# One tile of every probe split by columns between VectorE and ScalarE, and one ScalarE copy moved behind the last probe

## The chip, the cores and the metric

The program runs on one core of one Trainium2 chip. The metric is the device time of one execution in microseconds. Three runs of the kernel before gave 778.98, 779.17 and 779.84 us, median 779.17 us; the execution that was profiled took 779.45 us.

## The reference, cut to what matters

The reference is a stack of four graph layers on 1354 rows of 256 features with one 1354x1354 adjacency matrix. The change lies in the third layer. There, twice, a row of attention logits is turned into a sparse softmax: only the largest entries that together hold 90% of the row's mass are kept.

```
logits = Q @ W2 @ K.T / TAU
idx = jnp.argsort(-logits, axis=1)
csum = jnp.cumsum(jax.nn.softmax(vals, axis=1), axis=1)
k_i = jnp.sum(csum < P_NUC, axis=1) + 1
...
for s in range(STEPS):
    A = _adj_from_feats(Xa, W1, W2, W3)
    Xf = Rf @ Xf
    Xb = Rb @ Xb
    Xa = A @ Xa
    Z = Z + (Xf @ U1[s] + Xb @ U2[s] + Xa @ U3[s])
```

The kernel does not sort. In the second step it looks for each row's threshold by a search: a probe computes, for a trial threshold, the mass of all entries at or above it, and the bracket around the threshold is narrowed.

## The kernel before, in words

The 1354 rows stand as 11 tiles of 128 rows (the last has 74), each 1354 columns wide, in `probs`. The stages of the second step that matter here run side by side on the engines:

**VectorE** runs `search` (nine probes, n = 0 to 8, each through `narrow` and `mass_shared`), then `gather_candidates` (11 tiles, each one comparison and eight `max` instructions), `close_in` (small probes on 64 candidates a row), and then `settle_search`, which calls `recheck`: a tenth pass n = 9 through `mass_shared` with the threshold that was found. After that, for each tile, `scan_ties`, `mark_kept` on VectorE, and a multiplication on GpSimd (line 478) make the kept weights, which TensorE turns and multiplies.

In `mass_shared` (lines 1406 to 1423) VectorE writes the negated limits of the tiles that ScalarE takes (line 1409), which signals `probe_ready`. It then goes through the first tiles itself (line 1413, one instruction a tile: compare, multiply, sum), does the `add_back` steps that `ADD_AT` lists, waits for `share_ready`, and puts ScalarE's sums together (lines 1420 and 1422). The small instructions of `update` and `choose` (lines 1435 to 1464) make the next probe's limit. `link` makes the engine wait for the instruction just issued, `lag` for the one before it.

**ScalarE** runs `share_mass` (line 1034 on) for the last four tiles of a pass, in n = 2 and n = 3 for the last three (`SHARED`): a Relu with the limit as bias and a sum (line 1041), then a Sign with a sum (line 1043). Between the probes its queue holds copies for TensorE, at fixed places: `take_neighbours` behind n = 1, `take_gu` of tiles 0 to 5 behind n = 2 and of 6 to 10 ahead of n = 3 (lines 1108, 1109), and `take_back` (lines 1114, 1117) at the places that `BACK_AT` lists, tiles 0 and 1 behind n = 5, 2 behind n = 6, 3 and 4 behind n = 7, 5 behind n = 8, and 6 to 10 behind that, ahead of `share_mass(9)`.

**TensorE** meanwhile computes the neighbours' sums, `sx_times_u`, and then walks 11 row tiles (`walk_back`, `attended_before`), which end in two PSUM banks a tile. ScalarE's `take_back(t)` copies from both, then VectorE's `add_back(t)` (lines 1401, 1404) adds from both, and only then may TensorE write these banks again for tile t + 4. VectorE's `add_back` steps stand in n = 6 (tiles 0, 1), n = 7 (2), n = 8 (3), n = 9 (10), in the gathering of candidates (4 to 7, `ADD_IN_WINDOW`), and behind `close_in` (8, 9).

**GpSimd** adds a bias to 11 tiles of `x3` (line 472) once SyncE's loads behind the walk have landed, and has the multiplications of line 478 behind these in its queue.

Of the kernel before, what the change touches and what calls it, by code (L numbers as in the profile page):

```python
# [14 lines left out]
ALU = mybir.AluOpType  # L15
ACT = mybir.ActivationFunctionType
# [18 lines left out]
SX_PROBE = 1  # L35
GU_AT = {2: range(0, 6)}
GU_FIRST = {3: range(6, 11)}
BACK_AT = {5: (0, 1), 6: (2,), 7: (3, 4), 8: (5,)}
ADD_AT = {6: (0, 1), 7: (2,), 8: (3,), 9: (10,)}
ADD_IN_WINDOW = {0: 4, 3: 5, 6: 6, 9: 7}  # L40
SHARED = (4, 4, 3, 3, 4, 4, 4, 4, 4, 4)
BELOW = 1.0 - 2.0 ** -24
FULL_PROBES = 40
FIRST_PROBE = 12.0
# [7 lines left out]
def gnn_stack(nc, x, adj, w0, diag1, bias0, w_sa, a_sa, w_gcnb, b_gcnb, wa, ba, wb, bb,  # L52
              w1, w2, w3, u1, u2, u3, gamma, beta, w_l3, b_l3, out):
    N, D = x.shape
    NT = -(-N // P)
# [7 lines left out]
    def rows(t):  # L63
        return P if t < NT - 1 else TAIL
# [4 lines left out]
    with ExitStack() as ctx:  # L69
        def sb(name, shape, dt=F32):  # L70
            return ctx.enter_context(nc.sbuf_tensor(name, shape, dt))

        def shared(name, shape, parts_name):

            with nc.sbuf_tensor(name, shape, F32) as plain:
                pass
            flat = [shape[0], int(np.prod(shape[1:]))]
            return plain, sb(parts_name, flat, F32R)
# [8 lines left out]
        probs, probs_parts = shared("probs", [P, NT, N], "probs_parts")  # L87
# [15 lines left out]
        waste = sb("waste", [P, N], BF16)  # L103
# [25 lines left out]
        dumps = (masked, scratch[:, N:2 * N], gT[:, 0:N])  # L129
# [39 lines left out]
        S = {n: stat[:, i, :] for i, n in enumerate(names)}  # L169
# [721 lines left out]
        def _(act):  # L891
            ch = Chain(act, act_step)
# [56 lines left out]
            for g, group in enumerate(GROUPS):  # L949
                w = width(group)  # L950
                for jt in range(NT):
                    n = NT * g + jt
                    if n % 2 == 0:
                        r = rows(jt)
# [3 lines left out]
            for t in range(NT):  # L958
                r = rows(t)
                ch.tell(nc.scalar.activation(waste[0:r, :], probs[0:r, t, :], ACT.Copy,  # L960
                                             accum_out=S["rowsum"][0:r, t:t + 1]), rowsum_ready)
# [23 lines left out]
            for t in range(NT):  # L985
                r = rows(t)
                ch.tell(nc.scalar.activation(probs[0:r, t, :], left[0:r, :], ACT.Identity,
                                             bias=gpre[0:r, t, 2:3]), score_ready)
            for t in range(NT):
                r = rows(t)  # L990
# [8 lines left out]
            for g, group in enumerate(GROUPS):  # L999
                for t in group:  # L1000
                    r = rows(t)
# [32 lines left out]
            def share_mass(n):  # L1034


                act.wait_ge(probe_ready, n + 1)
                for t in range(NT - SHARED[n], NT):
                    r = rows(t)
                    limit = S["spred"][0:r, t:t + 1]  # L1040
                    ch.link(nc.scalar.activation(waste[0:r, :], probs[0:r, t, :], ACT.Relu, bias=limit,  # L1041
                                                 accum_out=S["ssum"][0:r, t:t + 1]))
                    ins = nc.scalar.activation(waste[0:r, :], waste[0:r, :], ACT.Sign,  # L1043
                                               accum_out=S["scount"][0:r, t:t + 1])
                    if t < NT - 1:
                        ch.link(ins)
                    else:
                        ch.tell(ins, share_ready)
# [55 lines left out]
            def take_gu(t):  # L1104
                r, b = rows(t), t % 8
                dr, dc = S["rinv"][0:r, t:t + 1], S["cinv"][0:r, t:t + 1]
                act.wait_ge(gu_made, t + 1)
                ch.link(nc.scalar.activation(fb[0:r, t, 0:D], ps[0:r, b, 0:D], ACT.Copy, scale=dr))
                ch.tell(nc.scalar.activation(fb[0:r, t, D:2 * D], ps[0:r, b, D:2 * D], ACT.Copy, scale=dc), gu_taken)

            def take_back(t):
                r = rows(t)
                act.wait_ge(sfb_made, t + 1)
                ch.tell(nc.scalar.activation(y[0:r, t, :], ps[0:r, t % 4, 0:D], ACT.Copy,  # L1114
                                             scale=S["rinv"][0:r, t:t + 1]), forth_ready)
                act.wait_ge(xu_made, t + 1)
                ch.tell(nc.scalar.copy(h[0:r, t, :], ps[0:r, 4 + t % 4, D:2 * D]), xu_taken)
# [3 lines left out]
            for t in range(NT + 1):  # L1121
                if t < NT - 1:
                    turned_weights(0, t + 1)
                if t < NT:
                    r = rows(t)
# [5 lines left out]
                if t >= 1:  # L1131
                    r, q = rows(t - 1), (t - 1) * P
# [7 lines left out]
            for k in range(probes):  # L1140
# [5 lines left out]
                for t in GU_AT.get(k, ()):  # L1146
                    take_gu(t)
                for t in BACK_AT.get(k, ()):
                    take_back(t)
            done = sum(len(tiles) for tiles in BACK_AT.values())  # L1150
            for t in range(done, NT):
# [38 lines left out]
        def _(dve):  # L1190
            ch = Chain(dve, dve_step)
            V = nc.vector
# [49 lines left out]
            for g, group in enumerate(GROUPS):  # L1242
                w = width(group)
                for jt in range(NT):
                    n = NT * g + jt
                    if n % 2:
                        r = rows(jt)
# [28 lines left out]
            for c in range(C):  # L1276
                ch.link(V.memset(w_left[:, c, :], 1.0))
                ch.link(V.tensor_scalar(w_left[:, c, :], w_left[:, c, :], ps[:, 4, 2 * c:2 * c + 1], None, ALU.mult))
                ins = V.tensor_copy(w_hh[:, c, D + 2:D + 3], ps[:, 4, 2 * c + 1:2 * c + 2])
# [26 lines left out]
            for t in range(NT):  # L1306
                r = rows(t)
# [3 lines left out]
            for t in range(NT):  # L1311
                r = rows(t)
# [83 lines left out]
            def add_back(t):  # L1396

                r = rows(t)
                row = y[0:r, t, :]
                dve.wait_ge(forth_ready, t + 1)  # L1400
                ch.tell(V.scalar_tensor_tensor(row, ps[0:r, t % 4, D:2 * D], S["cinv"][0:r, t:t + 1], row,
                                               ALU.mult, ALU.add), back_added)
                dve.wait_ge(xu_taken, t + 1)
                ch.tell(V.tensor_tensor(row, ps[0:r, 4 + t % 4, 0:D], row, ALU.add), xu_added)

            def mass_shared(c, limit, n):

                theirs = slice(NT - SHARED[n], NT)
                V.tensor_scalar(S["spred"][:, theirs], limit[:, theirs], -BELOW, None, ALU.mult).then_inc(  # L1409
                    probe_ready, 1)  # L1410
                for t in range(NT - SHARED[n]):
                    (c.link if t == NT - SHARED[n] - 1 else c.lag)(
                        V.scalar_tensor_tensor(dumps[t % 2], probs[:, t, :], limit[:, t:t + 1], probs[:, t, :],  # L1413
                                               ALU.is_ge, ALU.mult, accum_out=S["mass"][:, t:t + 1]))
                for t in ADD_AT.get(n, ()):
                    add_back(t)
                if n == 1 + len(SEARCH):
                    show_threshold()
                dve.wait_ge(share_ready, n + 1)
                c.link(V.tensor_tensor(S["scount"][:, theirs], S["scount"][:, theirs], S["spred"][:, theirs],  # L1420
                                       ALU.mult))
                c.link(V.tensor_tensor(S["mass"][:, theirs], S["ssum"][:, theirs], S["scount"][:, theirs],
                                       ALU.subtract))

# [81 lines left out]
            def mass_goal():  # L1506
                ch.link(V.tensor_scalar(S["goal"], S["zsum"], P_NUC, None, ALU.mult))
                ch.link(V.tensor_scalar(S["under"], S["goal"], BELOW, None, ALU.mult))
                ch.link(V.tensor_scalar(S["lo"], S["zsum"], LEAST, None, ALU.mult))
# [252 lines left out]
            def show_threshold():  # L1762
                ch.tell(V.tensor_scalar(S["tneg"], S["tstar"], -1.0, None, ALU.mult), threshold_ready)
# [133 lines left out]
            for t in range(NT):  # L1897
                r = rows(t)
# [30 lines left out]
```

## Time and profile before

| | us |
|---|---|
| median of three runs | 779.17 |
| the profiled execution, and its span | 779.45, 777.7 |
| TensorE busy in the span | 679.9 (87%) |
| VectorE busy | 547.0 (70%) |
| ScalarE busy | 397.9 (51%) |
| GpSimd busy | 67.8 (9%) |

The span is the part of the execution that the trace covers; the 1.75 us around it are outside. Busy shares are means over stages with different limits: TensorE is nearly full from 443 to 592 us and does next to nothing from 592 to 622 us, while VectorE is nearly full in both. The groups of rows further down give start, duration, engine, line, operands and, in square brackets, how long the engine had been idle and who ended that.

### The profile page before, as it was taken

How to read it: one execution, taken by the hardware profiler on the slowest of the kernel's cores; microseconds unless marked ns; L12 is line 12 of the kernel's file. 1: busy time of each engine (PE TensorE's matmuls, PEld its weight loads, DVE VectorE, ACT ScalarE, POOL GpSimd, SP SyncE). 2: the span in 40 equal slices, each digit the busy share in tenths (PEclk: the TensorE clock that was granted, in tenths of full speed). 3: DMA queues.
4: the chain of work that ended last, by engine and by line, in shares of the span. 5: the costliest groups of instructions: out<-in, count | busy, mean ns of one | idle time of the engine just before them, and what ended most of it. 6: DMA issues, size and time to landing. Idle time of an engine off the chain costs nothing.

```text
span 777.7 us, 8552 instructions
## 1 busy us (share of the span) xinstructions
PE 679.9 (87%) x2865; PEld 454.0 (58%) x2865; DVE 547.0 (70%) x1302; ACT 397.9 (51%) x631; POOL 67.8 (9%) x73
## 2 busy tenths in 40 slices
PE   2999999999996698998899799999994088798897
PEld 2755764578863447995554344444441077576797
DVE  6423337944454888742899989979999967888762
ACT  4382138901333834442889979870003677686300
POOL 0300000002023000000000000000001733220000
PEclk9999999999998999999999999999997579899999
DMA  8500000001000000000000100000002000000001
GB/s 320 184 13 0 1 27 1 0 4 38 28 29 3 0 1 2 1 2 1 1 0 0 48 0 0 1 0 0 2 0 85 1 1 1 0 1 0 1 24 51
DMA packets 13980, 16.98 MB, mean 22 GB/s; under 512 B 3962, under 2 KB 12578, under 8 KB 13932
## 3 DMA queue, kind: packets, MB, share of 16 engines
q1 hardware_dynamic: 13244, 16.00, 6.0%
q10 hardware_dynamic: 688, 0.39, 0.2%
q8 instruction: 23, 0.38, 0.2%
q14 instruction: 25, 0.20, 0.1%
HBM read 13.62 MB, written 2.77 MB: 21 GB/s over the span
## 4 chain that ended last, share of the span: by engine, by line
PE 59%; DVE 27%; ACT 7%; issue 3%; POOL 2%; DMA 1%; DVEq 0%; ACTq 0%; SPq 0%; POOLq 0%
PE ps L490 46%; PE ps L856 4%; DVE cand L1580 3%; DVE xres L1691 2%; PE ps L702 2%; DVE probs L1384 2%; PE ps L528 2%; PE ps L863 2%; DVE cand L1374 2%; POOL probs L478 2%; DVE gT L1591 2%; DVE xres L1575 1%; DVE xres L1413 1%; DVE xres L1757 1%; PE ps L616 1%
## 5 line engine op out<-in xcount | busy, mean ns | idle before, releaser
L1413 DVE SCALAR_TENSOR_TENSOR xres<-probs,stat 128x1354 f32<-128x1354 f32 x72 | 114.2, 1650 | 0.0
L490 PE MATMUL ps<-wide,adjT 128*128 128x512 f32 (+3 forms) x242 | 106.4, 595 | 0.0
L490 PE MATMUL ps<-adjT,h 128*128 128x512 f32 (+3 forms) x264 | 103.0, 549 | 1.8 <-DVE probs L1384 1.8
L490 PEld LDWEIGHTS ps<-wide,adjT 128*128 128x128 f32 (+3 forms) x242 | 45.5, 188 | 59.8 <-issue 59.8
L490 PEld LDWEIGHTS ps<-adjT,h 128*128 128x128 f32 (+1 forms) x264 | 50.3, 193 | 50.5 <-issue 41.4
L1041 ACT ACTIVATE waste<-probs,stat 128x1354 bf16<-128x1354 f32 (+1 forms) x38 | 54.1, 1425 | 15.9 <-DVE stat L1409 14.8
L490 PE MATMUL ps<-h,gT 128*128 128x257 f32 (+3 forms) x242 | 57.8, 396 | 0.0
L702 PE MATMUL ps<-ident,probs 128*128 128x128 f32 (+2 forms) x220 | 31.3, 298 | 25.5 <-POOL probs L478 24.4
L490 PE MATMUL ps<-wide,probs 128*128 128x257 f32 (+3 forms) x242 | 53.4, 380 | 0.0
L490 PEld LDWEIGHTS ps<-h,gT 128*128 128x128 f32 (+3 forms) x242 | 46.8, 197 | 8.1
L1043 ACT ACTIVATE waste<-waste 128x1354 bf16<-128x1354 bf16 (+1 forms) x38 | 50.6, 1333 | 1.2
L490 PEld LDWEIGHTS ps<-wide,probs 128*128 128x128 f32 (+3 forms) x242 | 44.6, 185 | 7.8
L490 PE MATMUL ps<-wb,y 128*128 128x512 f32 (+1 forms) x88 | 40.9, 606 | 5.0 <-DMA wb<-in_L_gnn_U 4.2
L472 POOL TENSOR_TENSOR wide<-wide,rowv 128x256 f32<-128x256 f32 (+1 forms) x11 | 14.0, 1274 | 358.7 <-DMA wide<-x_rows 357.9
L490 PE MATMUL ps<-wide_parts,gT_parts 128*128 128x256 f32 (+3 forms) x242 | 44.2, 285 | 1.0 <-ACT gT_parts L1078 1.0
L490 PE MATMUL ps<-wb,hT 128*128 128x256 f32 (+5 forms) x176 | 40.5, 384 | 5.1 <-ACT hT L933 2.8
L702 PEld LDWEIGHTS ps<-ident,probs 128*128 128x128 f32 (+2 forms) x220 | 26.7, 154 | 29.2 <-POOL probs L478 15.8
L490 PE MATMUL ps<-adjT,wide 128*128 128x512 f32 (+3 forms) x110 | 40.7, 531 | 0.0
L490 PEld LDWEIGHTS ps<-wb,hT 128*128 128x128 f32 (+1 forms) x176 | 31.9, 185 | 13.9 <-ACT hT L933 3.2
L490 PE MATMUL ps<-gT_parts 128*128 128x512 f32 (+3 forms) x66 | 27.0, 411 | 11.8 <-ACT probs L1022 7.6
L490 PEld LDWEIGHTS ps<-wide_parts,gT_parts 128*128 128x128 f32 (+3 forms) x242 | 36.4, 184 | 1.2 <-ACT gT_parts L1078 1.2
L1114 ACT ACTIVATE y<-ps,stat 128x256 f32<-128x256 f32 (+1 forms) x11 | 5.2, 473 | 57.8 <-PE ps L490 57.6
(269 smaller groups left out, 1254.7 us busy)
## 6 DMA issues: line engine op xcount, KB each, us to landing
probs<-in_adj SPq DMA_DIRECT2D x10, 677.0 KB, 14.4
wb<-in_L_gnn_U SPq DMA_DIRECT2D x6, 256.0 KB, 3.0
x_rows<-xres SPq DMA_DIRECT2D x10, 128.0 KB
wide<-x_rows SPq DMA_DIRECT2D x1, 1280.0 KB
out_rows<-xres SPq DMA_DIRECT2D x10, 128.0 KB
xres<-in_x SPq DMA_DIRECT2D x2, 512.0 KB, 5.7
probs<-in_adj SPq DMA_DIRECT2D x1, 391.4 KB
wb<-in_L_gnn_weight ACTq DMA_DIRECT2D x1, 256.0 KB, 4.8
```

The source lines that it names most:

```text
L478: ch.tell(nc.gpsimd.tensor_tensor(probs[0:r, t, :], masked[0:r, :], probs[0:r, t, :], ALU.mult), product_ready)
L490: last = pe.matmul(dst, lhsT, rhs, start=(k == 0), stop=(k == len(pairs) - 1))
L528: last = pe.transpose(bank(n % 4, rows(jt), r, q * P), probs[0:r, t, jt * P:jt * P + rows(jt)], ident[0:r, 0:r])
L702: last = pe.transpose(bank(job % (5 - step), rows(jt), r, q * P), row[:, jt * P:jt * P + rows(jt)], ident[0:r, 0:r])
L856: pe.matmul(layer3_place(it), lhsT, rhs, start=(first and k == 0), stop=False)
L863: ins = pe.matmul(layer3_place(it), adj_low[cut], v_high[0:rows(jt), jt, :], start=False, stop=(jt == NT - 1))
L1041: ch.link(nc.scalar.activation(waste[0:r, :], probs[0:r, t, :], ACT.Relu, bias=limit, accum_out=S["ssum"][0:r, t:t + 1]))
L1043: ins = nc.scalar.activation(waste[0:r, :], waste[0:r, :], ACT.Sign, accum_out=S["scount"][0:r, t:t + 1])
L1374: V.max(few[0:r, t, 8 * k:8 * k + 8], psf[0:r, at + first:at + end]))
L1384: ch.tell(V.tensor_scalar(probs[0:r, t, :], psf[0:r, b:b + N], -1.0, None, ALU.mult, ALU.min, accum_out=S["nmax"][0:r, t:t + 1]), nmax_ready)
L1413: V.scalar_tensor_tensor(dumps[t % 2], probs[:, t, :], limit[:, t:t + 1], probs[:, t, :], ALU.is_ge, ALU.mult, accum_out=S["mass"][:, t:t ...
L1580: ch.lag(V.max(cand[0:r, t - 1, 8 * k:8 * k + 8], dumps[(t - 1) % 3][0:r, first:end]))
```

## The change

Each pass of `mass_shared` now divides one more tile. The first of ScalarE's tiles (tile 7, in n = 2 and 3 tile 8) is cut at column 448: VectorE takes columns 0 to 447 in an instruction of its own, ScalarE columns 448 to 1353 in both of its passes, and VectorE adds the two sums with one more instruction. In ScalarE's queue `take_back(4)` moves from behind n = 7 to behind n = 8, ahead of `take_back(5)`.

```diff
-BACK_AT = {5: (0, 1), 6: (2,), 7: (3, 4), 8: (5,)}
+BACK_AT = {5: (0, 1), 6: (2,), 7: (3,), 8: (4, 5)}
+CUT = 7 * 64
@@ share_mass
+                    first = CUT if t == NT - SHARED[n] else 0
-                    ch.link(nc.scalar.activation(waste[0:r, :], probs[0:r, t, :], ACT.Relu, bias=limit,
+                    ch.link(nc.scalar.activation(waste[0:r, first:N], probs[0:r, t, first:N], ACT.Relu, bias=limit,
-                    ins = nc.scalar.activation(waste[0:r, :], waste[0:r, :], ACT.Sign,
+                    ins = nc.scalar.activation(waste[0:r, first:N], waste[0:r, first:N], ACT.Sign,
@@ mass_shared
-                for t in range(NT - SHARED[n]):
-                    (c.link if t == NT - SHARED[n] - 1 else c.lag)(
-                        V.scalar_tensor_tensor(dumps[t % 2], probs[:, t, :], limit[:, t:t + 1], probs[:, t, :],
-                                               ALU.is_ge, ALU.mult, accum_out=S["mass"][:, t:t + 1]))
+                both = NT - SHARED[n]
+                for t in range(both):
+                    c.lag(V.scalar_tensor_tensor(dumps[t % 2], probs[:, t, :], limit[:, t:t + 1], probs[:, t, :],
+                                                 ALU.is_ge, ALU.mult, accum_out=S["mass"][:, t:t + 1]))
+                c.link(V.scalar_tensor_tensor(dumps[both % 2][:, 0:CUT], probs[:, both, 0:CUT], limit[:, both:both + 1],
+                                              probs[:, both, 0:CUT], ALU.is_ge, ALU.mult,
+                                              accum_out=S["f1"][:, both:both + 1]))
...
-                c.link(V.tensor_tensor(S["scount"][:, theirs], S["scount"][:, theirs], S["spred"][:, theirs],
-                                       ALU.mult))
+                c.lag(V.tensor_tensor(S["scount"][:, theirs], S["scount"][:, theirs], S["spred"][:, theirs],
+                                      ALU.mult))
+                c.link(V.tensor_tensor(S["ssum"][:, both:both + 1], S["ssum"][:, both:both + 1],
+                                       S["f1"][:, both:both + 1], ALU.add))
                 c.link(V.tensor_tensor(S["mass"][:, theirs], S["ssum"][:, theirs], S["scount"][:, theirs],
                                        ALU.subtract))
```

## Rows read from the trace of the kernel before

**Rows 1.** Chain that ended last, 419 to 623 us: start, duration, what.

```profile
419.80 19.14 PE ps L490 x44
...
512.09 1.53 ACT waste L1041 x2
...
619.24 3.05 POOL probs L478
```

**Rows 2.** Timeline of VectorE, probes and gathering: start, duration, then as said above.

```profile
401.27 0.16 DVE L1420 TENSOR_TENSOR stat<-stat 128x4 f32<-128x4 f32 x1 [1.35 <-ACT waste L1043]
...
430.00 1.63 DVE L1413 SCALAR_TENSOR_TENSOR xres<-probs,stat 128x1354 f32<-128x1354 f32 x1
...
431.68 0.16 DVE L1420 TENSOR_TENSOR stat<-stat 128x3 f32<-128x3 f32 x1
...
432.28 0.18 DVE L1438 TENSOR_TENSOR stat<-stat 128x22 f32<-128x22 f32 x1
432.38 0.17 DVE L1439 SCALAR_TENSOR_TENSOR stat<-stat 128x22 f32<-128x22 f32 x1
...
449.11 0.16 DVE L1420 TENSOR_TENSOR stat<-stat 128x3 f32<-128x3 f32 x1 [2.15 <-ACT waste L1043]
...
505.38 0.16 DVE L1420 TENSOR_TENSOR stat<-stat 128x4 f32<-128x4 f32 x1 [0.37 <-ACT waste L1043]
...
507.00 1.62 DVE L1413 SCALAR_TENSOR_TENSOR xres<-probs,stat 128x1354 f32<-128x1354 f32 x1
...
524.18 0.16 DVE L1420 TENSOR_TENSOR stat<-stat 128x4 f32<-128x4 f32 x1 [5.27 <-ACT waste L1043]
...
560.66 0.47 DVE L1401 SCALAR_TENSOR_TENSOR y<-ps,stat,y 128x256 f32<-128x256 f32 x1
```

**Rows 3.** Timeline of ScalarE between the probes.

```profile
439.02 0.47 ACT L1108 ACTIVATE wide<-ps,stat 74x256 f32<-74x256 f32 x1 [0.21 <-PE ps L490]
...
511.68 0.37 ACT L1117 COPY h<-ps 128x256 f32<-128x256 f32 x1 [1.67 <-PE ps L814]
...
591.55 0.37 ACT L1117 COPY h<-ps 74x256 f32<-74x256 f32 x1 [1.68 <-PE ps L814]
596.41 1.42 ACT L1041 ACTIVATE waste<-probs,stat 128x1354 bf16<-128x1354 f32 x1 [4.50 <-DVE stat L1409]
```

**Rows 4.** Groups by form, VectorE, 560 to 600 us: shapes, count | busy us, mean ns.

```profile
L1591 DVE SCALAR_TENSOR_TENSOR gT<-cand,stat 128x64 f32<-128x64 f32 x55 | 11.7, 282 | 0.2
L1413 DVE SCALAR_TENSOR_TENSOR xres<-probs,stat 128x1354 f32<-128x1354 f32 x3 | 4.7, 1624 | 0.0
```

**Rows 5.** Groups by form, ScalarE, whole span.

```profile
L1043 ACT ACTIVATE waste<-waste 128x1354 bf16<-128x1354 bf16 x28 | 37.3, 1333 | 0.9
...
L1003 ACT ACTIVATE y<-y 128x256 f32<-128x256 f32 x10 | 4.2, 416 | 22.9 <-DVE y L1329 22.8
```

**Rows 6.** Timeline of GpSimd: its eleven additions, then two stretches of them.

```profile
599.61 14.80 POOL L472 TENSOR_TENSOR wide<-wide,rowv 128x256 f32<-128x256 f32 x11 [357.92 <-DMA wide<-x_rows]
...
601.61 5.95 POOL L472 TENSOR_TENSOR wide<-wide,rowv 128x256 f32<-128x256 f32 x3
...
611.26 3.14 POOL L472 TENSOR_TENSOR wide<-wide,rowv 128x256 f32<-128x256 f32 x4
```

**Rows 7.** Timeline of VectorE in the tenth pass and behind it.

```profile
600.87 2.08 DVE L1413 SCALAR_TENSOR_TENSOR xres<-probs,stat 128x1354 f32<-128x1354 f32 x1
...
610.43 0.16 DVE L1420 TENSOR_TENSOR stat<-stat 128x4 f32<-128x4 f32 x1
```

**Rows 8.** Timeline of TensorE, turning and multiplying two tiles of weights.

```profile
677.60 2.61 PE L702 MATMUL ps<-ident,probs 128*128 128x128 f32 x11 [4.19 <-POOL probs L478]
680.00 6.33 PE L490 MATMUL ps<-h,gT 128*128 128x257 f32 x22
687.64 1.42 PE L702 MATMUL ps<-ident,probs 128*128 128x128 f32 x11 [1.32 <-POOL probs L478]
688.90 4.95 PE L490 MATMUL ps<-h,gT 128*128 128x257 f32 x22
```

## The prediction

> **What bounds the kernel now.** Start with the chain that ended last [rows 1]. From 419.80 us it runs through TensorE: 44 matmuls that end at 438.9, a load of weights that they release, and then the walk over row tiles. At 512.09 it leaves TensorE and goes on ScalarE's part of a probe (line 1041), through VectorE's gathering and closing in, and to GpSimd's first multiplication at 619.24. TensorE ends its walk at about 591.4 and then has next to nothing to do until about 622. So from 512 to 619 us the search sets the time, and before that the search and the walk run side by side, each at its own pace; what a probe saves is worth something only if it arrives at 619.24.
>
> The second view is VectorE's own timeline [rows 2]. Its line 1420, which puts ScalarE's sums together, is idle before for 1.35 us in probe 0; the same pattern stands in probes 1, 4 and 5. In probe 2 it follows VectorE's own last tile by 1.68 us and waits for nothing. In probe 3 it waits 2.15 us, in probe 7 0.37 us, and in probe 8 5.27 us. Each wait names ScalarE.
>
> The third is ScalarE's timeline, for why it is late in probe 8 [rows 3]. Its copy behind probe 7, `take_back(4)`, waits 1.67 us for TensorE and starts at 511.68, and only then does ScalarE begin its share at 512.09, although VectorE had begun probe 8 at 507.00 [rows 1, 2].
>
> **Prices.** VectorE's compare-and-sum takes 282 ns at 64 columns and 1624 ns at 1354 [rows 4]: 1.040 ns a column. From one to the next whole tile is 1.55 us (600.87 is the fourth start of the tenth pass, whose share on ScalarE began at 596.41, 0.2 us behind VectorE) [rows 3, 7]. The last tile's start stands 1.68 us ahead of line 1420 [rows 2]; with 448 columns that is 1.68 - 906 x 0.00104 = 0.74. VectorE's part thus ends 1.55 + 0.74 - 1.68 = 0.61 us later. ScalarE's activation without a bias operand takes 416 ns at 256 columns and 1333 ns at 1354 [rows 5]: 0.835 ns a column, so two passes without 448 columns save 0.75 us. The trace has no such passes at 906 columns; the ends are 0 (a pass costs what it costs) and 0.88 us (the whole-pass share, 448/1354 of 2 x 1.333 us), and I take 0.75 because the slope comes from the same engine and nearly the same form. The new addition goes out right behind an instruction that it doesn't wait for, as line 1439 behind 1438, 0.10 us [rows 2]; then line 1422 waits for it as it did for line 1420. Bounds are 0 and 0.2 us, value 0.10.
>
> **The sum, pass by pass** (gain so far in brackets).
> Probe 0: VectorE was done 1.35 us ahead of 401.27, at 399.92, and is now done at 400.53; ScalarE moves from 401.27 to 400.52. They meet. Gain 0.74 - 0.10; I take 0.61, since where two engines meet the later of both counts [0.61]. Probe 1 the same [1.22].
> Probe 2: VectorE was last, so it loses 0.61 + 0.10 [0.51].
> Probe 3: ScalarE's copies ahead of it end with one that waits for TensorE at 439.02 [rows 3], and that TensorE work runs on from 419.80 without a gap [rows 1]. ScalarE's share thus begins at the same time as before and ends 0.75 earlier, at 448.36 in place of 449.11. VectorE, with 2.15 us of slack, 0.51 of gain and 0.61 more to do, is done before that. Whatever was gained until then, the gain behind probe 3 is 0.75 - 0.10 [0.65].
> Probes 4 and 5: like probe 0 [1.87].
> Probe 6: VectorE has two `add_back` behind its tiles and is last: -0.71 [1.16].
> Probe 7: VectorE was done at 505.38 - 0.37 = 505.01; 0.61 more makes it last by 0.24, and 0.10 comes on top [0.82].
> Probe 8: `take_back(4)` is no longer ahead of ScalarE's share, which begins with the probe. VectorE was done at 524.18 - 5.27 = 518.91 and is now done 0.61 later, 4.66 before line 1420's old place; less 0.10 that is 4.56 [5.38]. This is nearly all of the change.
>
> What hides the moved copy: it now runs on ScalarE behind probe 8, while VectorE does `update` and a first gathering tile of 1.6 us; it takes about 0.9 us, two copies like those of line 1117 (0.37 us), and tile 4 has been ready since 511.7. Tile 4 was copied by 512.05 and tile 10 by 591.92 [rows 3], so the walk gives a tile every 13.3 us and tile 7 at 552.0. The last `add_back` of the gathering, of tile 7, stood at 560.66 [rows 2] and comes at 555.3: 3.3 us of slack, and the earlier ones have more, as the walk is the slower of both. TensorE itself needs tile 4's banks for tile 8, four tiles on, at about 551, and gets them at about 522, so its walk ends as before. No DMA or SyncE step moves.
>
> Tenth pass: it would begin at 590.8. ScalarE still has `take_back(10)`, which ends at 591.92 [rows 3], so its share begins 1.1 us late, and ends at 591.95 + 12.09 - 0.75 = 603.3 (12.09 is 512.09 to 524.18). VectorE needs until about 604.8, so that is hidden, with 1.5 us of slack. VectorE loses 0.61 + 0.10 again. It gets something back: from 600.87 on four of its tiles take 2.08 in place of 1.62 us [rows 7, 4], beside GpSimd's additions from 599.61 on [rows 6]; with the pass earlier only the seventh tile and the piece still fall into them, so two delays of 0.46 fewer, +0.92 [5.6].
>
> From there all moves together if GpSimd is free. Its multiplication at 619.24 would begin at 613.6. GpSimd's additions start when SyncE's load lands, which follows the end of the walk, so at 599.61 as before, and they ended at 614.40 [rows 6]. They have two paces: 5.95 / 3 = 1.98 us each beside VectorE's big tiles, 3.14 / 4 = 0.79 behind them; 5 x 2.0 + 6 x 0.79 is their 14.8. With VectorE's tiles gone after 603.3, only two go at the slow pace, and the additions end at about 599.6 + 3.6 + 9 x 0.79 = 610.3, before 613.6. The Trainium skill, SBUF — State Buffer, section "Who interferes with whom", says that a VectorE instruction with two SBUF inputs and a GpSimd instruction that reads SBUF hold a shared port one at a time, not by parts; by that rule the two paces are waiting and the queue shortens as just worked out, by a view of fixed durations it does not (the first rival).
>
> Nothing behind 622 us hangs on another clock: TensorE's loads are long there, ScalarE's table load and copy end 5.6 earlier too. So the profiled execution goes from 779.45 to 773.85. It lay 0.28 above the median of the runs, so the forecast for the median is 779.17 - 5.6 = 773.6.
>
> **Rivals.** (1) *GpSimd takes the place of the search.* Its additions keep 14.80 us and end at 614.40; the multiplication starts at 614.42, 4.8 earlier than before: 774.4. For it: the queue's end is within a microsecond of need. Against: the two paces [rows 6].
> (2) *ScalarE's share doesn't shrink*, the lower end of its price. Probes 0, 1, 4, 5 then lose 0.10, probe 3 leaves -0.10, probe 6 -0.71, probe 7 about -0.4; probe 8 still gives 4.5, so 3.1 enters the tenth pass, which gives back nothing net: 776.1. Against: the slope [rows 5].
> (3) *TensorE's clock, slower than before.* In the last stage a turn and a product take 2.61 and 6.33 us at the 1.2 GHz level after an idle stretch of 4.19 us, and 1.42 and 4.95 at 2.4 GHz after 1.32 us of idle [rows 8]: 2.57 us a tile. Everything there moves by 5.6 us, and which gaps let the clock fall may change. One tile more at the lower level gives 776.2, one fewer 771.0 at most, as part of it lies beside VectorE. It decides from three more tiles on: 3 x 2.57 = 7.7 against 5.6, 781.3, slower.
> (4) *The sums differ in their last bits* and leave a row open, so that the branch `dig(1)` runs: 8 probes of some 17 us and more, over 900 us. The comparison at the end has to fail for a row that is flagged, which it didn't.
> (5) *The walk is what counts* and the search is hidden: no change. Against: TensorE is idle from 591 to 622.
>
> **Chances.** Forecast 0.62 (own range 772.9 to 774.3), rival 1 0.12, rival 2 0.09, rival 3 with one or two more tiles 0.05, with one fewer 0.04, with three or more 0.03, rival 4 0.02, rival 5 0.03. What a measurement can tell from no change is 0.2%, 1.6 us. Faster takes the first three, one fewer and most of one or two more: 0.90; same 0.05; slower 0.05. The range leaves out the slow ends and half of one fewer: 772.3 to 776.4.
>
> **What would show it.** Line 1420's idle time near 0 in probes 0, 1, 4, 5 and none in 7 and 8; about 1.4 us in probe 3; line 1041 at 906 columns near 1.05 us and line 1413 at 448 near 0.68; line 1420 of probe 8 at 518.7 in place of 524.2; 11 additions on GpSimd in some 10.7 us; line 478 first at 613.6. An idle line 1420 of 0.7 us in probe 0 would mean rival 2, a line 478 that follows line 472 at once rival 1. The forecast is wrong if the first of line 478 comes at 613.6 and the end does not move with it.

## The result, and the profile after

The changed kernel takes **771.3 us** (median of its four runs, 770.38 to 772.46) against 779.5 us for the kernel before, run beside it (four runs, 778.98 to 781.29): a ratio of 0.9892, with 95% between 0.9867 and 0.9916. That is 8.2 us faster, where 5.6 was forecast, and 771.3 lies below the forecast's range. Its profiled execution took 770.39 us, with a span of 768.6, against 777.7 before.

From the page of the kernel after: busy time of each engine with its share of the span and its instructions, then the shares of the chain that ended last, by engine and line, then one group of TensorE's instructions (busy us, mean ns of one).

```profile
PE 677.7 (88%) x2865; PEld 452.6 (59%) x2865; DVE 552.5 (72%) x1332; ACT 391.2 (51%) x631; POOL 63.5 (8%) x73
...
PE 44%; DVE 43%; ACT 6%; issue 4%; POOL 2%; DMA 1%; DVEq 0%; ACTq 0%; POOLq 0%
...
L491 PE MATMUL ps<-adjT,h 128*128 128x512 f32 (+3 forms) x264 | 101.4, 542 | 1.8 <-DVE probs L1386 1.8
```

Before, the chain was 59% TensorE and 27% VectorE. Now it stays on VectorE from probe 0 to the end of the tenth pass, and the walk is nowhere in it. One line of TensorE is not touched by the change and still is 1.6 us quicker: 101.4 in place of 103.0 us. That turns out to matter.

VectorE's timeline of the kernel after (start, duration, engine, line, operation, tiles, and in brackets the idle time before and what ended it). Line 1417 is the new piece, 1425 the old 1420, 1427 the new addition, 1411 the limit with which a probe begins.

```profile
387.09 0.17 DVE L1411 TENSOR_SCALAR stat<-stat 128x4 f32<-128x4 f32 x1
...
398.02 0.68 DVE L1417 SCALAR_TENSOR_TENSOR xres<-probs,stat 128x448 f32<-128x448 f32 x1
...
398.74 0.16 DVE L1425 TENSOR_TENSOR stat<-stat 128x4 f32<-128x4 f32 x1
398.82 0.15 DVE L1427 TENSOR_TENSOR stat<-stat 128x1 f32<-128x1 f32 x1
...
445.18 0.16 DVE L1425 TENSOR_TENSOR stat<-stat 128x3 f32<-128x3 f32 x1
...
501.20 0.16 DVE L1425 TENSOR_TENSOR stat<-stat 128x4 f32<-128x4 f32 x1
...
515.45 0.16 DVE L1425 TENSOR_TENSOR stat<-stat 128x4 f32<-128x4 f32 x1
...
587.51 0.17 DVE L1411 TENSOR_SCALAR stat<-stat 128x4 f32<-128x4 f32 x1
...
598.44 1.14 DVE L1417 SCALAR_TENSOR_TENSOR xres<-probs,stat 128x448 f32<-128x448 f32 x1
...
601.11 0.69 DVE L1427 TENSOR_TENSOR stat<-stat 128x1 f32<-128x1 f32 x1
```

Where [rows 2] had waits of 1.35, 2.15, 0.37 and 5.27 us, no bracket is left: VectorE is last in every probe, at 445.18 (probe 3) too, where 1.4 us were to remain. The piece takes the predicted 0.68 us; in the tenth pass, beside GpSimd, it takes 1.14, and the tiny addition behind it 0.69.

ScalarE's timeline and GpSimd's, same kernel:

```profile
503.08 1.05 ACT L1043 ACTIVATE waste<-probs,stat 128x906 bf16<-128x906 f32 x1 [2.08 <-DVE stat L1411]
...
514.88 0.37 ACT L1119 COPY h<-ps 128x256 f32<-128x256 f32 x1
...
589.41 1.05 ACT L1043 ACTIVATE waste<-probs,stat 128x906 bf16<-128x906 f32 x1
```

```profile
597.11 10.32 POOL L473 TENSOR_TENSOR wide<-wide,rowv 128x256 f32<-128x256 f32 x11 [356.78 <-DMA wide<-x_rows]
610.17 3.05 POOL L479 TENSOR_TENSOR probs<-xres,probs 128x1354 f32<-128x1354 f32 x1 [2.74 <-DVE xres L1764]
```

In probe 8 ScalarE's share begins with the probe, not behind `take_back(4)` as in [rows 3]; the copy runs behind the share, and its last part, at 514.88, ends before VectorE has put probe 8 together (515.45). GpSimd's additions take 10.32 us where [rows 6] had 14.80, and then it waits 2.74 us for VectorE.

Three marks cut each execution: the limit of probe 0, the limit of the tenth pass, and GpSimd's first multiplication (line 478, now 479). With the span:

| | probe 0 | tenth pass | multiplication | span | search | pass | rest |
|---|---|---|---|---|---|---|---|
| before | 388.91 | 596.15 | 619.24 | 777.7 | 207.24 | 23.09 | 158.5 |
| after | 387.09 | 587.51 | 610.17 | 768.6 | 200.42 | 22.66 | 158.4 |

Of the 9.1 us between the two spans, 1.8 stand ahead of probe 0, where nothing is changed; 6.8 come in the search, where 5.4 were forecast; 0.4 in the tenth pass, where 0.2 were.

Probe by probe (limit to next limit, before and after): 15.09 and 14.45 in probe 0, 15.32 and 15.99 in probe 2, 16.25 and 14.82 in probe 3, 13.91 and 13.27 in probes 4 and 5, 14.55 and 15.23 in probe 6, 13.91 and 14.25 in probe 7; in probe 8, limit to the putting together, 17.25 and 12.63. Only probe 3 stands off its forecast: it gave 1.43 us by itself, not 0.14.

### The profile page after: what moved, and what is told of

The parts are those of the page before. It is cut to its first block, busy times and chain, and to the rows that moved or that the text cites. A ratio compares the mean times of both kernels' runs of the same rounds, so it can differ in the third digit from the quotient of the medians.

```text
span 768.6 us, 8582 instructions
## 1 busy us (share of the span) xinstructions
PE 677.7 (88%) x2865; PEld 452.6 (59%) x2865; DVE 552.5 (72%) x1332; ACT 391.2 (51%) x631; POOL 63.5 (8%) x73
## 4 chain that ended last, share of the span: by engine, by line
PE 44%; DVE 43%; ACT 6%; issue 4%; POOL 2%; DMA 1%; DVEq 0%; ACTq 0%; POOLq 0%
PE ps L491 32%; DVE xres L1415 14%; PE ps L857 4%; DVE cand L1587 3%; PE ps L703 2%; DVE xres L1698 2%; DVE probs L1386 2%; PE ps L864 2%; PE ps L529 2%; DVE cand L1376 2%; POOL probs L479 2%; DVE gT L1598 2%; DVE xres L1582 1%; DVE xres L1764 1%; PE ps L617 1%
## 5 line engine op out<-in xcount | busy, mean ns | idle before, releaser
L1415 DVE SCALAR_TENSOR_TENSOR xres<-probs,stat 128x1354 f32<-128x1354 f32 x72 | 112.3, 1626 | 0.0
L491 PE MATMUL ps<-adjT,h 128*128 128x512 f32 (+3 forms) x264 | 101.4, 542 | 1.8 <-DVE probs L1386 1.8
L1043 ACT ACTIVATE waste<-probs,stat 128x1354 bf16<-128x1354 f32 (+2 forms) x38 | 50.5, 1329 | 15.5 <-DVE stat L1411 14.4
L703 PE MATMUL ps<-ident,probs 128*128 128x128 f32 (+2 forms) x220 | 31.4, 299 | 26.0 <-POOL probs L479 24.9
L1045 ACT ACTIVATE waste<-waste 128x1354 bf16<-128x1354 bf16 (+2 forms) x38 | 47.0, 1236 | 1.2
L473 POOL TENSOR_TENSOR wide<-wide,rowv 128x256 f32<-128x256 f32 (+1 forms) x11 | 9.5, 867 | 357.6 <-DMA wide<-x_rows 356.8
```

Of the source, the lines that this page charges most:

```text
L491: last = pe.matmul(dst, lhsT, rhs, start=(k == 0), stop=(k == len(pairs) - 1))
L703: last = pe.transpose(bank(job % (5 - step), rows(jt), r, q * P), row[:, jt * P:jt * P + rows(jt)], ident[0:r, 0:r])
L1043: ch.link(nc.scalar.activation(waste[0:r, first:N], probs[0:r, t, first:N], ACT.Relu, bias=limit, accum_out=S["ssum"][0:r, t:t + 1]))
L1045: ins = nc.scalar.activation(waste[0:r, first:N], waste[0:r, first:N], ACT.Sign, accum_out=S["scount"][0:r, t:t + 1])
L1415: c.lag(V.scalar_tensor_tensor(dumps[t % 2], probs[:, t, :], limit[:, t:t + 1], probs[:, t, :], ALU.is_ge, ALU.mult, accum_out=S["mass"][: ...
```

## The experiments

Medians of all kernels. Each was set against runs of the kernel before in the same session, of which the three sessions had 23, 15 and 23, with medians 778.29, 777.86 and 777.94 us (775.9 to 780.6 over all).

| kernel | median us | ratio [95%] | search | pass | rest |
|---|---|---|---|---|---|
| before_again | 777.22 | 0.9992 [0.9979, 1.0004] | 206.79 | 23.21 | 158.4 |
| after_again | 772.25 | 0.9919 [0.9895, 0.9942] | 201.73 | 22.90 | 160.0 |
| move_only | 772.30 | 0.9928 [0.9911, 0.9945] | 201.81 | 21.83 | 160.2 |
| split_only | 778.27 | 1.0007 [0.9994, 1.0021] | 205.59 | 24.28 | 159.4 |
| cuts_chosen | 769.82 | 0.9905 [0.9886, 0.9923] | 200.32 | 23.27 | 158.5 |
| cut_192 | 771.36, one run | none | 200.76 | 22.65 | 158.4 |
| one_addition | 775.69 | 0.9972 [0.9955, 0.9989] | 206.03 | 20.99 | 160.0 |
| warm_gap | 786.05 | 1.0118 [1.0098, 1.0139] | 200.34 | 22.95 | 174.0 |
| bridge_before | 777.58 | 1.0001 [0.9987, 1.0016] | 206.38 | 23.24 | 158.4 |
| bridge_after | 771.07 | 0.9914 [0.9897, 0.9931] | 200.42 | 22.54 | 158.4 |
| bridge_cuts | 771.25 | 0.9915 [0.9898, 0.9933] | 198.79 | 24.19 | 158.4 |
| warm_short | 776.02 | 0.9976 [0.9963, 0.9989] | 200.40 | 22.64 | 164.2 |

**1. Both kernels once more** (before_again, after_again; no edit).

> The kernel before, unchanged, profiled once more. Theory A (the change itself gives the 5.6 us of the sum; the other 2.6 of the 8.2 us measured come from stages that the change doesn't touch and that differ from one execution to another: probe 0 began at 387.1 in place of 388.9 us, and the 88 matmuls ahead of TensorE's copy work took 31.4 in place of 33.0 us): a fresh profile of this kernel shows one or both of the short forms at least in some execution, and its runs spread over some 2 us, 777 to 781. Theory B (the change itself moves those stages, through the program's layout or TensorE's clock): probe 0 begins at 388.9 and the 88 matmuls take 33.0 us again, and no run comes below 778.5.

> The changed kernel, unchanged, profiled once more. Theory A: its runs lie in two heaps some 2 us apart (770.4 and 772.3 seen), and its profile may show probe 0 at 388.9 and the 88 matmuls at 33.0 us, as the kernel before had. Theory B: probe 0 at 387.1 and 31.4 us again in its profile.

The gain this time is 6.3 us by the ratio (4.5 to 8.2 by the interval; 6.0 between the medians), not 8.2: 5.6 is inside this interval and outside the first (6.5 to 10.4). The four traces also show what differs in probe 3. TensorE's timeline of before, before_again, after and after_again, in this order, the matmuls of line 490 (491 after) that multiply by the neighbours, and what follows:

```profile
385.93 33.00 PE L490 MATMUL ps<-adjT,h 128*128 128x330 f32 x88 [1.80 <-DVE probs L1384]
```

```profile
385.22 31.38 PE L490 MATMUL ps<-adjT,h 128*128 128x330 f32 x88 [1.77 <-DVE probs L1384]
418.22 7.11 PE L490 MATMUL ps<-wb,y 128*128 128x512 f32 x16 [1.62 <-ACT y L1100]
```

```profile
384.11 31.38 PE L491 MATMUL ps<-adjT,h 128*128 128x330 f32 x88 [1.78 <-DVE probs L1386]
416.35 8.82 PE L491 MATMUL ps<-wb,y 128*128 128x512 f32 x20 [0.86 <-ACT y L1102]
```

```profile
385.53 33.01 PE L491 MATMUL ps<-adjT,h 128*128 128x330 f32 x88 [1.80 <-DVE probs L1386]
```

Behind the same wait of 1.8 us the same 88 matmuls take 33.0 us in two of the executions and 31.4 in the other two, one of each kernel. The windows from 384 to 390 us of before and of after show why (busy time and count of PE, PEld, DVE, ACT and POOL, then the granted clock as a share of full speed, DMA share, GB/s):

```profile
384.00:390.00 6.00, 4.20 (x10) 2.68 (x10) 3.94 (x13) 4.08 (x7) 0.00 (x0) 0.72 0.01 3
```

```profile
384.00:390.00 6.00, 5.89 (x21) 4.07 (x22) 3.97 (x13) 4.16 (x8) 0.00 (x0) 1.00 0.01 3
```

A granted clock of 0.72 is a stretch partly at the 1.2 GHz level; 1.00 is all at 2.4. The very first pair thus compared a late TensorE with an early one. Compared like with like, from probe 0's start to where probe 3's sums are put together: 60.20 before and 59.46 after_again, 0.74 us, where 0.75 was forecast; 59.66 before_again and 58.09 after, 1.57 us. (Of the 1.43 us of probe 3 in the first pair, 0.5 is the difference between the two forms of the kernel before, 16.25 and 15.73.) The second number is what the prediction did not see. Where the 88 matmuls are quick, TensorE's next work waits for ScalarE's copies behind probe 1: 1.62 us in before_again, 0.86 in after, whose ScalarE gets to them earlier. So there the split pulls TensorE along by 0.76 us. In the late form this idle time is 0.87 us in before (385.93 + 33.00 to the 419.80 of [rows 1]) and as much in after_again, and nothing is pulled.

ScalarE's timeline shows what holds its share in probe 3, its last copy for TensorE and then the share, in before_again and then in after:

```profile
437.77 0.47 ACT L1108 ACTIVATE wide<-ps,stat 74x256 f32<-74x256 f32 x1
438.27 0.47 ACT L1109 ACTIVATE wide<-ps,stat 74x256 f32<-74x256 f32 x1
438.77 1.43 ACT L1041 ACTIVATE waste<-probs,stat 128x1354 bf16<-128x1354 f32 x1
```

```profile
435.57 0.47 ACT L1110 ACTIVATE wide<-ps,stat 74x256 f32<-74x256 f32 x1 [0.73 <-PE ps L491]
436.07 0.47 ACT L1111 ACTIVATE wide<-ps,stat 74x256 f32<-74x256 f32 x1
436.58 1.05 ACT L1043 ACTIVATE waste<-probs,stat 128x906 bf16<-128x906 f32 x1
```

In before_again no bracket stands ahead of the last copy: there ScalarE's own row of copies holds the share, and not TensorE, as the prediction had read from [rows 3]. In after the last copy waits for TensorE again. Counted from probe 0 the share begins at 50.58 and at 49.49 us, so it comes 1.09 us earlier, 0.76 with TensorE and 0.33 from ScalarE's own queue; and it is 0.75 shorter. That is more than VectorE can follow, which is last in after and puts the sums together 1.57 us earlier.

**2. The move alone and the split alone.** move_only keeps the four whole tiles on ScalarE; split_only puts the old order of copies back:

```diff
 # split_only, against the kernel after
-BACK_AT = {5: (0, 1), 6: (2,), 7: (3,), 8: (4, 5)}
+BACK_AT = {5: (0, 1), 6: (2,), 7: (3, 4), 8: (5,)}
```

> The kernel before with only the copy of the fifth walk tile moved behind probe 8; no tile is split. My sum: probe 8 falls from 17.2 to 12.3 us (4.9 us), and the tenth pass begins 4.9 us earlier, so that one of its tiles in place of four runs beside GpSimd's additions (3 x 0.46 = 1.4): 6.2 us faster than before, which is more than the 5.6 of both parts, since the split loses 0.7 in each of probes 2, 6 and the tenth pass. If the split is what earns the gain (rival), this is under 2 us.

> The changed kernel with the copy of the fifth walk tile back behind probe 7, so only the split. My sum: probes 0, 1, 4, 5 gain 0.6 each, 2 and 6 lose 0.7, 7 loses 0.3, but probe 8's end stays tied to TensorE's fifth walk tile and ends 0.65 earlier; the tenth pass loses 0.7: 0 us, within 0.4 of the kernel before. Rival (the split earns the gain by itself): 2 us or more faster.

By the medians the move alone has the whole of the changed kernel's gain, to within what can be told: 772.30 against 772.25. The split alone has none. The profile of after_again is of the late form and that of move_only of the quick one. Like with like, from probe 0 to the first multiplication, move_only takes 223.64 us, and after, bridge_after, warm_gap and warm_short take 223.08, 222.96, 223.29 and 223.04. So on top of the move the split is worth some 0.4 to 0.7 us by the profiles, less than the medians can tell. VectorE's timeline says why, move_only first (probe 8 and tenth pass), then split_only (probe 8 and the last long tile of the tenth pass):

```profile
516.98 0.16 DVE L1420 TENSOR_TENSOR stat<-stat 128x4 f32<-128x4 f32 x1 [0.37 <-ACT waste L1043]
...
602.41 0.21 DVE L1420 TENSOR_TENSOR stat<-stat 128x4 f32<-128x4 f32 x1 [0.58 <-ACT waste L1043]
```

```profile
520.44 0.16 DVE L1425 TENSOR_TENSOR stat<-stat 128x4 f32<-128x4 f32 x1 [5.30 <-ACT waste L1045]
...
603.21 2.08 DVE L1415 SCALAR_TENSOR_TENSOR xres<-probs,stat 128x1354 f32<-128x1354 f32 x1
```

In split_only the 5.27 us of [rows 2] are still there, as 5.30: ScalarE is held by the copy. Its search is only 0.4 to 1.2 us shorter (205.59 against 206.03, 206.38 and 206.79 in the unsplit kernels of the same form that keep the old order), and its tenth pass takes 1.0 longer (24.28), since it has the four long tiles of [rows 7] and then the piece. With the move the wait shrinks to 0.37. The split then takes that away too and wins 0.6 in four probes, but pays in 2, 6, 7 and in the tenth pass, where move_only is 1.1 us quicker than after_again (21.83 and 22.90).

**3. Other cuts.** cut_192 gives VectorE 192 columns in place of 448. cuts_chosen gives each pass its own number:

```diff
-CUT = 7 * 64
+CUTS = (448, 448, 0, 448, 448, 448, 0, 0, 0, 1024)
```

> The changed kernel with the cut at 192 columns. From the slopes: VectorE's piece 282 + 128 x 1.04 = 415 ns, ScalarE's two passes 0.32 us shorter than a whole one. Passes 0, 1, 4, 5, counted from the limit's instruction to the first that puts ScalarE's sums together, go to about 12.04 us (12.36 before, 11.65 at 448) and are ended by ScalarE; passes 2 and 6 lose 0.34 in place of 0.61. If a pass of ScalarE's costs nearly the same at any width (rival), passes 0, 1, 4, 5 stay at 12.3.

> The changed kernel with the cut chosen pass by pass: 448 columns in passes 0, 1, 3, 4, 5, none in 2, 6, 7, 8 (there VectorE was last or nearly so), 1024 in the tenth pass (there ScalarE starts late behind its copy of the last walk tile). If the price of the split is 0.6 us of VectorE and 0.1 of the extra addition wherever VectorE is last, passes 2 and 6 give back 0.7 each, 7 and 8 some 0.3 each, the tenth pass 1.2 by an evener division: about 3 us faster than the changed kernel, some 9 below the kernel before. Rival (the passes are not what sets the time between 387 and 589 us, the walk is): no faster than the changed kernel.

cut_192 confirms the prices: ScalarE is last again in probe 0, and limit to putting together is 12.03 us. Its timelines, VectorE's, then ScalarE's:

```profile
398.71 0.41 DVE L1417 SCALAR_TENSOR_TENSOR xres<-probs,stat 128x192 f32<-128x192 f32 x1
...
399.82 0.16 DVE L1425 TENSOR_TENSOR stat<-stat 128x4 f32<-128x4 f32 x1 [0.69 <-ACT waste L1045]
```

```profile
388.05 1.26 ACT L1043 ACTIVATE waste<-probs,stat 128x1162 bf16<-128x1162 f32 x1 [1.68 <-DVE stat L1411]
```

ScalarE's first pass takes 1.05, 1.26 and 1.43 us at 906, 1162 and 1354 columns. cuts_chosen, 769.82, has the lowest median, yet its interval holds the changed kernel's ratios of every session (0.9892, 0.9919, and 0.9914 as bridge_after); no gain is shown. Its VectorE in probe 3:

```profile
445.15 0.16 DVE L1426 TENSOR_TENSOR stat<-stat 128x3 f32<-128x3 f32 x1 [2.03 <-ACT waste L1045]
```

Here TensorE's 88 matmuls were of the late form (32.96 us), and ScalarE's share hangs on them: what probe 2 gave back went into this wait, as the prediction had said for any gain ahead of probe 3. From 445.15 on probes 6 to 8 did give 1.4 us (140.92 against 142.33 to the tenth pass), and the tenth pass, with 1024 columns, took 0.6 back.

**4. GpSimd's additions.** Without the split and with the old copies, ten of the eleven additions (and their part of the result) are left out:

```diff
-                ch.tell(nc.gpsimd.tensor_tensor(x3[0:r, t, :], x3[0:r, t, :], rowv[0:r, 1, :], ALU.add),
+                if t == NT - 1:
+                    ch.tell(nc.gpsimd.tensor_tensor(x3[0:r, t, :], x3[0:r, t, :], rowv[0:r, 1, :], ALU.add),
-                    dve.wait_ge(x2_biased, NT)
+                    dve.wait_ge(x2_biased, 1)
```

> The kernel before, but GpSimd adds its bias to one tile of eleven only (the other ten are left out). If VectorE's long tiles of the tenth pass take 2.08 us because they take turns with these additions, only one of them is long and the pass is 1.4 us shorter, and with it the kernel. Rival (they are long for another reason, as the loads that land in these microseconds): four long tiles as before.

VectorE's timeline of the tenth pass:

```profile
597.57 2.08 DVE L1414 SCALAR_TENSOR_TENSOR xres<-probs,stat 128x1354 f32<-128x1354 f32 x1
...
599.58 1.62 DVE L1414 SCALAR_TENSOR_TENSOR xres<-probs,stat 128x1354 f32<-128x1354 f32 x1
```

One addition makes one tile long, where eleven made four [rows 7]; the pass to its putting together takes 12.91 us and not 14.28, which is three times 0.46. The median is 2.2 us below the kernel before, and the first multiplication comes 20.99 us behind the pass's start, 2.1 to 2.2 earlier: the 1.4 us, and 0.7 behind the putting together (8.81 us from there to the multiplication before, 8.08 here), where in before the additions still run. The Trainium skill, SBUF — State Buffer, section "Who interferes with whom", has a VectorE instruction with two SBUF inputs contend with a GpSimd instruction that reads SBUF. This run agrees, and so does the kernel after, whose additions ended in 10.32 us once fewer of VectorE's tiles lay beside them.

**5. Can the clock be held in the last stages?** Two groups of 512-column matmuls whose result nobody uses go into TensorE's idle time behind the walk, 24 and 20 of them in warm_gap, 12 and 9 in warm_short:

```diff
+            pe.wait_ge(back_added, 8)
+            keep_warm(24)
             pe.wait_ge(xu_added, NT)
...
             pe.wait_ge(unit_set, 1)
+            keep_warm(20)
             weights_times(1)
```

> The changed kernel with 44 more matmuls on TensorE into a bank that nobody reads: 24 between the end of the walk and the last add_back, 20 between the turning of the last weights and the first turned tile of the last stage. They compute nothing that is used. Theory A (the clock level in the last stage costs what the rows of before showed: 1.2 us a turn, 1.4 a product): the first turns take 1.4 in place of 2.6 us and the first product 4.95 in place of 6.1, and the kernel is 1.5 to 3.5 us faster than the changed one, with a smaller spread. Rival (the last stage waits for VectorE and GpSimd, so TensorE's level there is hidden): turns and product short, but the time the same within 0.5 us.

> The changed kernel with 12 and 9 unused matmuls in TensorE's long idle stretch in place of 24 and 20, whose instructions took 0.87 us each and outlasted the stretch by 14 us. Now they take about 10.4 and 7.8 us and end before the first turned tile at 613 us. Theory A: first turns 1.4 in place of 2.6 us, product 4.95 in place of 6.1; 1.2 to 3 us faster than the changed kernel. Rival (hidden behind VectorE and GpSimd): shorter turns but the same time within 0.5 us.

TensorE's timeline of warm_gap, then of warm_short:

```profile
610.38 17.43 PE L826 MATMUL ps<-adjT,ident 128*128 128x512 f32 x40 [0.73 <-ACT wb L1167]
627.65 2.56 PE L703 MATMUL ps<-ident,probs 128*128 128x128 f32 x22
```

```profile
607.00 10.35 PE L826 MATMUL ps<-adjT,ident 128*128 128x512 f32 x18 [6.29 <-ACT wb L1167]
617.18 2.57 PE L703 MATMUL ps<-ident,probs 128*128 128x128 f32 x22
...
630.74 2.61 PE L703 MATMUL ps<-ident,probs 128*128 128x128 f32 x11 [5.87 <-POOL probs L479]
```

One such matmul instruction is two records and takes 0.87 us, so warm_gap's second group outlasted the gap: some 14 us lost against the changed kernel. In warm_short the second group waited 6.29 us, then ran slower, 10.35 us for 18 records, and again ended some 5 us too late. Its first two turns do run at 1.28 us each (2.57 for 22), where 2.61 for 11 is the slow price of [rows 8]; but the next wait is 5.87 us, and the third turn takes 2.61 again. Both kernels are slower than the changed one (786.05 and 776.02), so theory A did not come true, and its rival did not either. What a held clock is worth in this stage was not measured: the cost of the filling hid it.

**6. Is it the clock behind the 1.8 us wait that spreads the runs?** The bridge_ kernels fill this wait with two matmuls whose result is not used, in the kernel before, in the one after, and in a third with its own cuts:

```diff
                 if step:
+                    for k in range(2):
+                        pe.matmul(bank(7, P, BANK), ident[:], adjT[:, 0, 0:BANK], start=True, stop=True)
                     pe.wait_ge(nmax_ready, 2 * NT)
 # bridge_cuts, in addition
-CUT = 7 * 64
+CUTS = (448, 448, 0, 448, 448, 448, 0, 0, 0, 448)
```

> The kernel before with two more 512-column matmuls on TensorE, into a bank that nobody reads, in the 1.8 us in which it waited ahead of its 88 matmuls (they compute nothing that is used). So far ten profiles fall in two groups: the 88 matmuls take 31.4 us where the granted clock was 1.00 behind that wait, 33.0 where it was 0.72 or 0.83. Theory A (the wait lets the clock fall in some executions): with work in it the 88 matmuls take 31.4 us; as probe 3 is tied to them, the mean comes down by up to 0.8 us, and the spread becomes smaller. Rival (the level there has another cause): 33.0 us is still seen, and the median is 0 to 0.5 us slower.

> The changed kernel with the same two matmuls. Theory A: 88 matmuls in 31.4 us, all runs near its quick ones (770 to 771), the spread halved. In probe 3 of the changed kernel VectorE is last when TensorE is quick and ScalarE when it is slow, so the same saving arrives here as in the kernel before. Rival: no change in median or spread.

> Cuts chosen pass by pass as before but 448 columns in the tenth pass (with 1024 VectorE was last there, 14.1 us in place of 13.5), and the two matmuls. Probe 3 is tied to TensorE when the passes ahead of it are quicker, so these gain nothing; passes 6, 7 and 8 keep their 1.3 us. Expected 1.3 to 2 us below bridge_after. Rival: the tenth pass is held by ScalarE's late start and takes that back, same time as bridge_after.

TensorE's timeline of bridge_before:

```profile
382.34 1.88 PE L690 MATMUL ps<-adjT,ident 128*128 128x512 f32 x4
384.26 31.38 PE L490 MATMUL ps<-adjT,h 128*128 128x330 f32 x88
```

The 88 took 31.38 us in all three. But the medians did not move beyond their intervals (1.0001 for the kernel before), and its twelve runs still spread from 776.0 to 780.7: the clock behind this one wait is not what spreads the runs of the kernel before. For the changed kernel the six runs of bridge_after lie between 769.1 and 772.1, those of after_again between 769.0 and 774.9, too few to settle it. The granted clock as a whole does go with the time: of the 61 runs of the kernel before, the 21 whose mean granted clock over the run was 0.959 or more took 775.9 to 777.5 us, the 40 below that 777.3 to 780.6. Which is cause and which effect these means do not show. What the pair gives is a comparison of the two kernels in one form: search 206.38 and 200.42, 5.96 us; to the first multiplication 229.62 and 222.96, 6.7 us. The medians of the two stand 6.5 us apart.

bridge_cuts has the shortest search, 198.79, and the longest pass, 24.19. VectorE's timeline of its tenth pass, then ScalarE's:

```profile
600.87 0.51 DVE L1428 TENSOR_TENSOR stat<-stat 128x4 f32<-128x4 f32 x1 [1.88 <-ACT waste L1047]
```

```profile
589.53 1.05 ACT L1045 ACTIVATE waste<-probs,stat 128x906 bf16<-128x906 f32 x1
```

ScalarE was held by the walk's last tile and began its share at 589.53, 3.6 us behind VectorE, which then waited 1.88. The search had become so early that the walk, which keeps its own pace, set the pass. That took the search's 1.6 us back.

## Why the prediction was wrong

The sign holds, and the mechanism but for probe 3; the time missed: 771.3 is 2.3 us below the forecast and 1.0 below the range. Its steps:

- **Prices**: right. The piece 0.68 us (0.68), ScalarE's pass at 906 columns 1.05 (1.05), the extra addition 0.08 (0.10). Probes 0, 1, 4 and 5 each gained 0.64 (0.61 net), 2 and 6 lost 0.67 and 0.68 (0.71), 7 lost 0.34 (0.34).
- **Probe 8**: right. 4.62 less 0.07 for the addition's delay is 4.55 (4.56), and move_only shows this is nearly all of the change. It hangs on when TensorE's fifth tile comes: the wait that the move removes is 5.27 and 5.38 us in before and before_again, 4.91 in bridge_before and 4.61 in one_addition.
- **Probe 3, "whatever was gained until then, the gain behind probe 3 is 0.75 - 0.10"**: failed. It took TensorE's start at 419.80 and with it the start of ScalarE's share as fixed, from one execution in which TensorE's matmuls ran the late way. So it is in after_again (0.74 measured). Of the fourteen profiles only three have the late form (before, after_again, cuts_chosen), and eleven the quick one (three of these with the wait filled). In the quick form the idle time ahead of TensorE's next work is ScalarE's doing, 1.62 us, and shortens by 0.76, and ScalarE's own copies ahead of its share move with its queue. Up to there 1.57 us were gained and not 0.75: this term was 0.8 too small in the usual form.
- **The moved copy is hidden**: right, it was over by 515.25, ahead even of the probe's end. **ScalarE's late start in the tenth pass is hidden**: right, 1.9 us late (589.41 against 587.51), and VectorE was last. It was not far off: bridge_cuts went past it.
- **Tenth pass, two delays fewer**: right in kind, 0.92 less 0.71 forecast as 0.2, 0.4 measured between the first two profiles and 0.3 and 0.7 in the other two pairs. In after_again the seventh tile and the piece are long, as forecast, and the putting together comes 0.31 us sooner behind the pass's start than before (13.97 and 14.28; 0.92 less 0.61 is the same 0.31); in after only the piece is (13.52). The one-column addition takes 0.69 in place of 0.15 beside GpSimd, which the sum did not price, though line 1422, which stands in its place before, took 0.58 there.
- **Rival 1** (GpSimd's queue): false. Its additions took 10.32 us (10.7 forecast), and it waits 2.74 us for VectorE. **Rival 2**: false by the 1.05 us. **Rival 4**: false, no run came near 900 us. **Rival 5**: false.
- **Rival 3** (the clock) was looked for in the last stage alone. There the first two profiles agree to 0.1 us; after_again lost 1.6 us at its end. (The product of 6.33 us that the rival prices as one at the 1.2 GHz level is so only in part: the granted clock of before is 0.50 from 680.0 to 682.8 us and 1.00 from there to its end.) TensorE's timeline of after_again, then of after:

```profile
712.39 3.08 PE L491 MATMUL ps<-wb,hT 128*128 128x256 f32 x8 [1.92 <-ACT hT L934]
```

```profile
709.68 1.99 PE L491 MATMUL ps<-wb,hT 128*128 128x256 f32 x8 [1.92 <-ACT hT L934]
```

 The same wait of 1.92 us, and then 3.08 or 1.99 us for the same eight matmuls; from 705 to 725 us the granted clock is 0.83 in after_again and 1.00 in after. move_only and one_addition have the longer end as well (160.2 and 160.0), at 0.83 too, and split_only stands between (159.4, at 0.91).
- **The base, "it lay 0.28 above the median of the runs", and the range built on it**: failed. Three runs between 778.98 and 779.84 were taken for the kernel's time. With 61 runs its medians are 777.9 to 778.3 and its runs spread over 4.7 us; only 10 of the 61 are as slow as the fastest of the first, 778.98. Whether chance or a condition of that first session made them slow is not shown. From 777.9 the same sum gives 772.3, and with the gain of like profiles in the quick form, 6.7 to 6.9 us (229.62 - 222.96 and 230.00 - 223.08), it gives 771.0 to 771.2. So the miss of 2.3 us is about half base (1.3 by these medians) and half gain (1.1 to 1.3), of which probe 3 is 0.8. The range allowed for unknown prices and nothing for either kernel's own spread of ±2 us.

Left open: what decides between the two forms behind one and the same wait. Probe 0's start lies between 385.75 and 388.91 us in the profiles of kernels that are the same up to there, and that goes at least in part with TensorE's clock further ahead: the three earliest starts (385.75, 385.83 and 386.55, in cuts_chosen, bridge_after and warm_short) are the three with a granted clock of 0.93 from 225 to 250 us, all others have 0.86 there; and TensorE's 88 matmuls of line 528 (529), which begin at 19.61 us in before and 19.08 in cuts_chosen, take 11.93 and 10.60. What decides that is open too.

## What to carry to other kernels

Where one engine's copy stands ahead of its share of a joint job and itself waits for a third engine, move the copy first: it gave about 6 us. Evening out the shares gave nothing while the copy stood there, and by the profiles some 0.4 to 0.7 us once it was gone. Before a start time in one profile is used as an anchor, ask what is idle just before it and who ends that idle time, and profile the kernel twice: here a second profile of the kernel before shows the other form. A range has to hold the kernel's own spread from run to run, on both sides of the comparison, besides the unknown prices.

## What the runs showed of the hardware

- After one and the same idle time of TensorE, 1.8 us, the granted clock from 384 to 390 us was 0.72 or 0.83 in some executions and 1.00 in others, worth 1.6 us over the 88 matmuls. After 1.92 us of idle near 710 us eight matmuls took 3.08 or 1.99 us, with 0.83 and 1.00 granted from 705 to 725 us.
- Over 61 runs of one kernel the mean granted clock parts the times: 775.9 to 777.5 us at 0.959 or more, 777.3 to 780.6 below.
- A one-column addition on VectorE, 0.15 us alone, took 0.69 us beside GpSimd's additions, and the 448-column piece 1.14 in place of 0.68.
- GpSimd's eleven additions took 14.80, 10.55 or 10.32 us, by how many of VectorE's long tiles lay beside them.
